# Causal attention of layers 2 and 3: the scores of tiles 0 and 1, and of tiles 2 and 3, made together in one step

## The edit

The scores are no longer those of tile s+3 in every step. They are made by a table of chunks: steps 1 to 4 keep tiles 4 to 7, step 5 makes tiles 0 and 1 of the next group, step 7 its tiles 2 and 3 (before: tile 3 in step 0, tile 0 in step 5, tile 1 in step 6, tile 2 in step 7). Steps 0 and 6 make none. VectorE evacuates in the same steps. In step 7 its copy of v, where there is one, stands between the two evacuations. Ahead of the first group four tiles are made instead of three. ScalarE's order is the same, and so is the amount of work.

```diff
+    SCORED_AT = {1: (4,), 2: (5,), 3: (6,), 4: (7,), 5: (8, 9), 7: (10, 11)}
+
+    def scored_at(n, s, side, more):
+        return [at(n, i)[:1] + (c, side if i < NT else 1 - side) for i in SCORED_AT.get(s, ())
+                if i < NT or more for c in chunks_of[i % NT]]
...
 # TensorE, start
-                    for i in range(3):
+                    for i in range(4):
                         scores(0, chunks_of[i][0], 0)
 # TensorE, group
-                        m, i = at(n, s + 3)
-                        qk = chunks_of[i] if s + 3 < NT or more else []
-                        qk_side = side if s + 3 < NT else 1 - side
...
-                        for c in qk:
+                        for m, c, qk_side in scored_at(n, s, side, more):
                             scores(m, c, qk_side)
...
 # VectorE, group
-                        m, i = at(n, s + 3)
-                        qk = chunks_of[i] if s + 3 < NT or more else []
+                        qk = scored_at(n, s, side, more)
...
-                        for c in qk[0:1]:
+                        for m, c, _ in qk[0:1]:
                             evacuate(m, c)
                         for u in units_at(n + 1, s) if more else ():
                             unit(u, MISC)
-                        for c in qk[1:2]:
+                        for m, c, _ in qk[1:2]:
                             evacuate(m, c)
```

## The program it belongs to

```python
# layer 2 (layer 3: k, v from 4 kv heads, repeated 4 times)
q, k, v = np.split(h @ W_qkv, 3, axis=2)              # each (4, 1024, 16, 64)
score = einsum('bihd,bjhd->bijh', q, k) / 64 ** 0.5
w = softmax(where(j <= i, score, -inf), axis=j)
x = x + ga * (einsum('bijh,bjhd->bihd', w, v) @ W_out)
```

## Baseline

| what | before |
|---|---|
| time, median of 3 runs | 4353.37 us (4352.77 to 4357.56) |
| the profiled execution's own time, its span | 4355.18 us, 4353.2 us |
| PE busy | 4027.4 us (93%) |
| DVE busy, ACT busy | 2658.4 us (61%), 2652.4 us (61%) |
| PE matmuls of the scores (L381), 3072 | 644.1 us busy |
| idle of DVE before L490 with the mask alone, ended by PE's scores | 298.7 us |
| idle of ACT before the copies of turns (L597), ended by PE | 633.6 us |
| granted TensorE clock, 2200 to 3000 us (layer 2) and 3200 to 4000 us (layer 3) | 1.00 and 0.99 |
| PE busy in those two stretches of 800 us | 786.70 us and 763.09 us |

### Profiler output for the unedited kernel

How to read it: one execution, slowest core, us unless ns; L and a number is a source line. 1 busy time by engine, 2 the same in 40 slices (tenths; PEclk the granted TensorE clock), 3 DMA queues, 4 the chain that set the end, 5 groups by cost and what they waited for, 6 DMA issues and landing times. The chain is left out here.

```text
span 4353.2 us, 82728 instructions
## 1 busy us (share of the span) xinstructions
PE 4027.4 (93%) x30810; PEld 2654.5 (61%) x30810; DVE 2658.4 (61%) x9101; ACT 2652.4 (61%) x5906; POOL 250.7 (6%) x296
## 2 busy tenths in 40 slices
PE   6999999998986999999999999999869999999997
PEld 4665565656753677775666666666636565655655
DVE  5666666564554422226767767677677767677676
ACT  1777777784334333337767767677547667676674
POOL 0111111110013000000000000000000000000000
PEclk7999999999998999999999999999989999999998
DMA  2000000001000000000000000000000000000000
GB/s 75 2 2 2 2 2 2 2 2 50 1 1 0 1 1 1 1 1 27 7 7 7 7 7 7 7 7 6 1 6 8 7 7 7 7 8 7 7 7 20
DMA packets 22130, 35.23 MB, mean 8 GB/s; under 512 B 4314, under 2 KB 18531, under 8 KB 21219
## 3 DMA queue, kind: packets, MB, share of 16 engines
q1 hardware_dynamic: 21730, 29.94, 2.2%
HBM read 27.84 MB, written 2.10 MB: 7 GB/s over the span
## 5 line engine op out<-in xcount | busy, mean ns | idle before, releaser
L597 ACT COPY pT_L<-ps_t 128x512 f32<-128x512 f32 (+1 forms) x1280 | 644.3, 546 | 638.4 <-PE ps_t L392 633.6
L589 ACT ACTIVATE sc_L<-sc_L,low_L 128x128 f32<-128x128 f32 (+7 forms) x1024 | 797.2, 780 | 23.2 <-DVE low_L L490 19.7
L392 PE MATMUL ps_t<-ident,sc_L 128*128 128x128 f32 x4608 | 662.2, 280 | 40.4 <-DVE sc_L L500 22.2
L392 PEld LDWEIGHTS ps_t<-ident,sc_L 128*128 128x128 f32 x4608 | 504.7, 141 | 296.8 <-issue 182.6
L381 PE MATMUL ps_s<-kT_L,qT_L 64*128 64x512 f32 (+3 forms) x3072 | 644.1, 521 | 4.2 <-DVE sc_L L484 1.7
L405 PE MATMUL ps_o<-pT_L,vv_L 128*64 128x256 f32 (+1 forms) x5120 | 554.5, 363 | 4.9 <-DVE oT_L L504 4.9
L500 DVE TENSOR_SCALAR sc_L<-sc_L,rinv_L 128x128 f32<-128x128 f32 (+7 forms) x1024 | 486.1, 517 | 18.3
L405 PEld LDWEIGHTS ps_o<-pT_L,vv_L 128*64 128x64 f32 x5120 | 347.8, 137 | 235.3 <-issue 41.8
L381 PEld LDWEIGHTS ps_s<-kT_L,qT_L 64*128 64x128 f32 x3072 | 248.7, 185 | 289.8 <-issue 170.5
L490 DVE CUSTOM_DVE_ANT_0 sc_L<-ps_s,mask_L 128x128 f32<-128x128 f32 (+3 forms) x512 | 230.5, 488 | 298.7 <-PE ps_s L381 298.7
L484 DVE TENSOR_SCALAR_CACHE_REDUCE sc_L<-ps_s 128x512 f32<-128x512 f32 x512 | 332.2, 686 | 125.2 <-PE ps_s L381 125.2
(11 more groups left out here) (334 smaller groups left out, 5435.2 us busy)
## 6 DMA issues: line engine op xcount, KB each, us to landing
wbuf_L<-in_wqkv SPq DMA_DIRECT2D x64, 192.0 KB, 2.3
f_w<-in_f_w SPq DMA_DIRECT2D x2, 2304.0 KB, 11.9
f_w<-in_f_w SPq DMA_DIRECT2D x2, 1024.0 KB, 6.5
out_x<-x SPq DMA_DIRECT2D x4, 512.0 KB, 3.2
wmod<-in_wmod SPq DMA_DIRECT2D x1, 1536.0 KB, 6.9
w_out<-in_w_out SPq DMA_DIRECT2D x2, 512.0 KB, 4.5
cos<-in_cos SPq DMA_DIRECT2D x1, 512.0 KB, 4.4
sin<-in_sin SPq DMA_DIRECT2D x1, 512.0 KB, 5.4
```

The costliest lines, as they stand in the source:

```text
L392: mm = nc.tensor.transpose(TURNED[c % 2][:, (q * H + h) * P:(q * H + h + 1) * P], t.sc[:, i % SLOTS, h, (k + q) * P:(k + q + 1) * P], t.id ...
L589: nc.scalar.activation(t.sc[:, i % SLOTS, h, 0:w], t.sc[:, i % SLOTS, h, 0:w], ACT.Exp, bias=t.low[:, r:r + 1], scale=-1.0, accum_out=t.rs ...
L597: nc.scalar.copy(t.pT[:, i // 2 % 2, k * H:(k + m) * H, (i % 2) * P:(i % 2 + 1) * P], TURNED[c % 2][:, 0:m * H * P].rearrange("p (j c) -> ...
```

## Measured

The edit hardly moved the run time (+0.45%).

The changed kernel takes 4373.15 us (median of 5 runs, 4372.48 to 4375.65); the kernel before 4353.38 us (5 runs, 4352.77 to 4357.56). The ratio is 1.0045, 95% interval 1.003 to 1.0059: the change makes the kernel 20 us slower. 4373 lies inside the forecast range of 4332 to 4375, at its upper end, and 13 us above the 4360 forecast; the slowest of the five runs, 4375.65, is just outside it. The outcome, slower by over 0.2%, had been given a chance of 0.34, and "within 0.2%", the likeliest, 0.39.

A forecast was written before the change was run, and what follows sets the result against it. TensorE was taken to bound both attention layers. The saving of at most 45 us was given back by later starts and waits, leaving 6 to 10 us more over 64 groups: 4360 us, range 4332 to 4375.

The forecast's parts named there:

- The bound and the saving: Each group: TensorE sets the pace, about 33 us; two blocks fewer save at most 0.7 us, 45 us over 64 groups.
- Step 5 to step 7: Step 5 grows 0.43 us, step 6 waits for ScalarE's copies and read of q; step 7 starts about 0.43 us later.
- Step 7 to step 1: Moving tile 3's scores leaves about minus 0.1 us; where VectorE copies v, tile 1's transposes wait about 0.35 us.
- the count of 64 equal groups: Both attention layers: a mean of plus 0.1 to 0.15 us a group, 64 times, 6 to 10 us more.
- The other side: Rival: ScalarE's reads do not hold TensorE up; the 45 us come in nearly full, 4308 us; no separate chance given.

## Looking back

### Why the prediction was right

**The main cause.** (A group is two heads; its steps 0 to 7 go through eight tiles of 128 query rows. A switch is the time at the start of a block of matmuls of another kind that is not streaming.) The kernel became 20 us slower mainly because the scores of tile 1 were taken out of step 6. They stood between the last transposes of tile 6 and the first of tile 7, where TensorE must wait for ScalarE anyway to empty one of the two PSUM tiles. Moved to step 5 beside those of tile 0, they cost 0.44 us there, and in step 6 a wait of 0.55 us takes their place. With this pair alone the kernel took 4379.65 us against 4356.6, 23 us more; with the other pair alone, tiles 2 and 3, it took 4355.42, no difference. The whole change measures 20 us, with tiles 2 and 3 saving about as much as they cost. With ScalarE's work reordered so that its read of q is not late, the first pair still cost 15.8 us (4365.38 against 4349.61), and 0.39 us in each full group. The prediction named this mechanism before the result: the scores of tile 1 had covered ScalarE's latency.

**The bound and the saving, right.** The prediction said that TensorE sets the pace, and that each block of scores pays about 0.35 us of switching, 0.15 us on the transposes ahead of it and 0.20 us of its own. The blocks do get cheaper: apart, tiles 0 and 1 took 0.42 and 0.63 us, together 0.86; the matmuls of the scores fell from 644.1 to 606.6 us in all. The Trainium skill, page "TensorEngine Tiling (Array Packing)", section "Key Properties", says that changing the tiling mode drains TensorE. The trace agrees so far as it can: the scores use half of the rows and the transposes all, and two blocks merged save 0.19 us; that it is a drain no run shows.

**Step 5 to step 7, right.** It said that all of step 7 would start about 0.43 us later, since ScalarE's copies and its read of q come later by what step 5 grew. It starts 0.43 us later. The reason was half right: the read of q ends the wait (0.23 us), but behind it stands the wait for the third copy, which the prediction mentioned only as ScalarE's copies following TensorE.

**Step 7 to step 1, right in size too.** It gave minus 0.55 us for moving tile 3 from step 0 into step 7, which with the 0.43 us in front left about minus 0.1 us, and plus 0.35 us where VectorE copies v too and so scales tile 1 late. With tiles 2 and 3 alone together a group gains 0.54 us where v is not copied and 0.23 us where it is. In the changed kernel the wait is 0.33 us, and such a group ends at plus 0.20 us. With the scaling put ahead of tile 3's evacuation it gains 0.10 us, and the kernel falls to 4358.55 us, 2 us over the kernel before. That shows the price of this order: 18 of the 20 us. It does not make the order the main cause: the kernel with tiles 2 and 3 alone together has that order and costs nothing in all (4355.42 us), since its saving pays for it (by an estimate of 1.4 to 1.6 us for each fall of TensorE's clock, three more than before, it would gain some 5 us without them), and the one with tiles 0 and 1 alone together is without it and costs 23 us. Both parts together explain the change; neither the 23 nor the 18 us is a share of the 20 that could be added to the other.

**The price outside these groups, missing.** The sum was 64 times 0.1 to 0.15 us, 6 to 10 us. The groups between the edges gave some 9 us. That this fits is in part luck: the quarter of the groups that copies no v was held to gain 0.1 us and loses 0.14, because there the pair of tiles 0 and 1 costs 0.67 us and not 0.43. The rest comes from where the steady pattern breaks: each of six ends of a batch adds 1.26 us, the last group of a batch 0.34 us, the start of a layer 1.8 and 1.2 us, for the most part by TensorE's clock, which falls there behind a wait of 2.19 us. At the end of a batch the kernel before waited 0.35 us for VectorE to scale tile 1 behind the last residual, with the scores of tile 3 made meanwhile. The changed kernel has nothing to do there and waits 1.41 us. The term that was mis-sized is the count of 64 equal groups: the edges are dearer, and add about 10 us. With them the measured 4373.15 us came within 2 us of the upper bound of the range, 4375; the range held, but not because these terms were in it.

**The other side.** The way to a faster kernel was that ScalarE's reads do not hold TensorE, with 4308 us. They do hold it. ScalarE is busy 61% of the time, yet what counts is a chain of transposes, copy and transposes in which each waits for the other.

**What the lateness of ScalarE is worth by itself.** Both exponentials of step 6 ahead of the third copy gave 16 us in the changed kernel (4360.4 us) and 8 us in the kernel before (4349.61 against 4357.23). So half of that was to be had before, and it is no measure of the change. The changed kernel with both reorderings, of VectorE's scaling and of ScalarE's exponentials, was not run.

### What to carry to other kernels

A small block of work between two steps that hand a double buffer to another engine may be free: count what it costs by the trace with the block gone, which here was 2.27 us instead of 2.31. Merging blocks to save a switch of 0.2 to 0.35 us pays only if the place they leave has no wait behind it. And a sum "per group times groups" has to be checked at the first and last group of each loop, where the other engines do something else.

### What the runs showed of the hardware

TensorE's clock fell behind some waits of 2.28 us and not behind others. In layer 3, once in each batch, TensorE waits for VectorE in step 6; in the kernel in which only tiles 2 and 3 were put together that was (windows: us, busy time of each engine, granted clock, DMA)

```profile
3433.70:3435.00 1.30, 1.28 (x9) 1.13 (x10) 1.26 (x7) 0.58 (x2) 0.00 (x0) 1.00 0.00 0
3435.00:3437.50 2.50, 2.50 (x10) 1.46 (x9) 0.94 (x2) 1.37 (x6) 0.00 (x0) 0.52 0.10 17
3437.50:3440.00 2.50, 2.26 (x14) 1.38 (x15) 1.21 (x7) 2.06 (x7) 0.00 (x0) 0.80 0.17 62
3440.00:3450.00 10.00, 9.53 (x74) 6.03 (x75) 7.07 (x21) 5.68 (x17) 0.00 (x0) 1.00 0.01 2
```

after these transposes:

```profile
3433.72 1.09 PE L399 MATMUL ps_t<-ident,sc_L 128*128 128x128 f32 x8 [2.29 <-DVE sc_L L504]
```

The granted clock is 0.52, near its lower level of 1.2 GHz, in the 2.5 us of the second row, and 0.80 in the next. What it costs is best read in the kernel before, in which the last group of a batch takes 33.35 us without the drop and 34.91 us with it: 1.6 us. In this trace the clock falls behind all four of these waits. The kernel before has the same wait (2.27 to 2.29 us) four times too, and in its trace the granted clock falls behind one of them only, the third (mean 0.91 from 3969 to 3987 us, 1.00 around the other three). In the changed kernel, where the scores of tile 1 come ahead of that wait and fill part of it, it is 1.08 us, and the clock does not fall behind any of the four. So putting tiles 0 and 1 together, which costs elsewhere, also shields these places, and the same 1.08 us without a drop stands at all four of them in each of the other four kernels that have this pair together; the kernel before with ScalarE's reordering, which keeps the wait, met the drop at all four (means of 0.90 and 0.91).

At the start of the two layers it is the other pair that counts. In each of the four kernels with tiles 2 and 3 together the wait there is 2.19 us and the clock falls behind it, both times; in the four others it is 1.89 or 1.90 us and the clock stays at 1.00, both times. So 1.90 us was never followed by a drop, 2.19 us always was, and 2.28 us was in nine places of twelve. Why one wait of 2.28 us is followed by a drop and another is not, the runs do not settle.
